# One block for the last three stages, the tower's loads in the first block, and the later stages' weights prepared early

**Profile.** How to read it: one execution, slowest core, us unless ns; L and a number is a source line. 1 busy time by engine, 2 the same in 40 slices (tenths; PEclk the granted TensorE clock), 3 DMA queues, 4 the chain that set the end, 5 groups by cost and what they waited for, 6 DMA issues and landing times. The chain is left out here.

```text
span 2119.6 us, 47057 instructions
## 1 busy us (share of the span) xinstructions
PE 1669.1 (79%) x18662; PEld 829.6 (39%) x18662; DVE 1419.9 (67%) x3471; ACT 932.1 (44%) x1331; POOL 776.1 (37%) x1017
## 2 busy tenths in 40 slices
PE   0766696577887762999938999999989659999998
PEld 0523364355554431344413444444444322222222
DVE  1444568477878752466559999999998336666664
ACT  0034310244444430455505776777767414444443
POOL 0022214467777650433333333344432012222221
PEclk9877798599999985899957999999999859999999
DMA  1000001455555521111123343434433100001000
GB/s 40 1 0 0 0 20 63 123 156 158 164 156 166 149 66 34 26 41 41 26 76 90 111 113 105 114 111 112 114 99 93 34 10 21 21 20 30 21 16 15
DMA packets 166633, 146.15 MB, mean 69 GB/s; under 512 B 92127, under 2 KB 145554, under 8 KB 166418
## 3 DMA queue, kind: packets, MB, share of 16 engines
q1 hardware_dynamic: 157202, 133.69, 22.5%
q0 software_dynamic: 9216, 9.50, 1.6%
HBM read 70.72 MB, written 71.31 MB: 67 GB/s over the span
## 5 line engine op out<-in xcount | busy, mean ns | idle before, releaser
L829 DVE TENSOR_REDUCE a_mx<-a_s 128x4 f32<-128x1024 f32 x256 | 309.6, 1219 | 10.1 <-PE a_s L997 5.6
L931 ACT ACTIVATE a_pr<-a_t 128x1024 f32<-128x1024 f32 x256 | 261.9, 1023 | 106.1 <-PE a_t L1044 66.0
L2411 DVE TENSOR_TENSOR f_act<-f_act,f_pg 128x1024 f32<-128x1024 f32 x128 | 156.1, 1219 | 129.8 <-ACT f_act L2466 105.0
L2466 ACT ACTIVATE f_act<-f_ph,f_b 128x1024 f32<-128x1024 f32 x128 | 139.4, 1115 | 63.9 <-PE f_ph L2531 63.8
L2055 DVE SCALAR_TENSOR_TENSOR f_g<-f_pl,f_nt,f_gate 128x512 f32<-128x512 f32 x128 | 90.2, 747 | 90.4 <-PE f_pl L2143 90.4
L765 POOL TENSOR_TENSOR a_parts<-a_rest,a_parts 128x512 bf16<-128x512 f32 x32 | 36.9, 1152 | 309.0 <-ACT a_parts L907 309.0
L2531 PE MATMUL f_ph<-f_xT,f_w 64*128 64x512 f32 x512 | 148.3, 656 | 0.0
L1062 PE MATMUL a_o<-a_pr,a_va 128*32 128x256 f32 x2048 | 141.6, 395 | 6.0 <-DVE a_hout L862 6.0
L2556 PE MATMUL f_py<-f_act,f_w 128*64 128x512 f32 x512 | 139.0, 621 | 0.4 <-DVE f_act L2411 0.4
L997 PE MATMUL a_s<-a_kst,a_qst 48*128 48x256 bf16 x1024 | 103.4, 283 | 39.1 <-DMA a_qst<-slots 24.5
L2095 ACT ACTIVATE f_h<-f_pl,f_t,f_s 128x512 f32<-128x512 f32 x128 | 92.6, 773 | 75.5 <-PE f_pl L2131 75.5
(11 more groups left out here) (419 smaller groups left out, 3641.2 us busy)
## 6 DMA issues: line engine op xcount, KB each, us to landing
slots<-a_parts SPq DMA_DIRECT2D x128, 192.0 KB
a_kst<-slots SPq DMA_DIRECT2D x128, 192.0 KB
a_qst<-slots SPq DMA_DIRECT2D x128, 192.0 KB
slots<-a_parts SPq DMA_DIRECT2D x128, 128.0 KB
slots<-a_parts SPq DMA_DIRECT2D x128, 64.0 KB
f_hin<-h_attn SPq DMA_DIRECT2D x32, 256.0 KB, 3.2
h_tower<-lg SPq DMA_DIRECT2D x16, 256.0 KB, 2.0
a_hin<-h_tower POOLq DMA_DIRECT2D x32, 128.0 KB, 5.4
```

The lines of the kernel that those rows point to most:

```text
L829: nc.vector.tensor_reduce(mx[g % 2][:, t, :, 2 * c:2 * c + 2], f, AX.X, ALU.max) \
L931: nc.scalar.activation(pr[g % 2][:, s, :, :].rearrange("p h n -> p (h n)"), banks(tchunk), ACT.Exp).then_inc(sem("p"), 1)
L2411: nc.vector.tensor_tensor(act2[e % 2][:, :, :], act1[e % 2][:, :, :], pg[:, :, :], ALU.mult) \
L2466: nc.scalar.activation(act1[e % 2][:, :, :].rearrange("p q n -> p (q n)"), ph[e % 2][:, :, :].rearrange("p q n -> p (q n)"), ACT.Gelu, bia ...
```

**Timings so far.**

| what | before |
|---|---|
| time, median of 3 runs | 2118.96 us (2116.41 to 2120.04) |
| the profiled execution: its time, its span | 2121.99 us, 2119.6 us |
| busy: TensorE, VectorE, ScalarE, GpSimd | 79%, 67%, 44%, 37% of the span |
| mean granted TensorE clock | 0.904 |
| attention weights: TensorE's first matmul | 19.59 us |
| tower: TensorE's first matmul | 52.48 us |
| `ffn0_gate`: first load | 797.83 us |
| `ffn0`: first expert matmul | 851.82 us |
| `attention1`: first scores | 1104.38 us |
| `ffn1`: first choice of experts | 1719.09 us |

**Computes.**

```python
h = tok_tower(x)      # embeddings, chunk mixing, 3 message rounds, logits    -> h0
h = h + attn0(norm(h))  # windows of 64, 8 heads of 8, softmax, projection    -> h1
h = h + ffn0(norm(h))   # gate from the mean over the batch:
                        #   feat = mean(x, 0); w = softmax(feat @ Wr + br)
                        #   8 experts of two BN layers and Wo, summed with w  -> h2
h = h + attn1(norm(h))  # relative position table, 8 heads, exact softmax     -> h3
h = h + ffn1(norm(h))   # 8 experts with gelu, the two largest logits gate    -> out
```

**Patch.** The block for the constants is gone; the identity is made by GpSimd and the constants by VectorE in the attention weights' block. There ScalarE also issues the tower's 29 loads. The table of the second attention (`hank`) is fetched there, but no longer awaited: its reversal goes into `attention0`, its transposes into `ffn0`'s start.

The loads for both ffn stages are issued by SyncE in the tower's block. Their folds (batch norm scales, products with `Wo`, the gamma and beta terms, bfloat16 parts of `b2`) are placed between iterations of `attention0`'s pipeline, with that stage's PSUM bank for the weights (`tchunk`).

`ffn0_gate`, `ffn0`, `attention1` and `ffn1` become one block with shared PSUM banks (three of 4 KB per partition, two of 2 KB) and shared buffers of the two ffn stages. Each stage's pipeline is a generator, so that single steps of the next can be placed in the tail of the one before.

```diff
 def attention_weights(...):
-                    sp.dma_start(hank1[:, n, :], bass.AP(dram_ext.tensor, h * EXT, [[1, P], [1, P]])) \
-                        .then_inc(sem("bT"), 16)
+                    sp.dma_start(given.hank[:, n, :], bass.AP(dram_ext.tensor, h * EXT, [[1, P], [1, P]])) \
+                        .then_inc(given.sem("hank"), 16)
+
+            @block.scalar
+            def _(act):
+                tower.loads(act)
+
+            @block.gpsimd
+            def _(pool):
+                nc.gpsimd.memset(K.ident[:, :], 0.0).then_inc(sem("ident"), 1)
...
             @block.vector
             def _(dve):
+                nc.vector.memset(K.onesD[:, :], 1.0 / D)
+                nc.vector.memset(K.mhalf[:, :], -0.5)
+                nc.vector.memset(K.eps[:, :], EPS)
+                given.zeros()
...
-                dve.wait_ge(sem("bT"), 16 * HEADS)
-                step(nc.vector.tensor_copy(A1.biasS[:, :, :], hank1[:, :, ::-1]))
...
 def chunk_tower(...):
             @block.sync
             def _(sp):
-                ld = sem("loaded")
-                sp.wait_ge(sem("vrow0"), 1)
...
+                later.loads(sp)
...
 def attention0(...):
-                                          "tally": tally}, NPR)
+                                          "tally": tally}, NPR, {2: lambda: later.powers(pool)})
...
-                in_order(ORDER0["DVE"], stages, NPR)
+                in_order(ORDER0["DVE"], stages, NPR, {2: lambda: later.columns(dve, tchunk), 3: lambda: later.scales(dve),
+                                                   4: lambda: later.folded(dve, tchunk)})
...
+                        if n == 0:
+                            pe.wait_ge(later.sem("folded"), 2)
...
-                in_order(ORDER0["PE"], stages, NPR)
+                in_order(ORDER0["PE"], stages, NPR, {0: lambda: later.turned(pe, tchunk), 1: lambda: later.products(pe, tchunk)})
...
+def later_weights(nc, ctx, a, K, F, G):
...
+    def scales(dve):
+        step = W.step
+        dve.wait_ge(sem("bnr"), 2)
+        for s, t, scale, col in ((F.s1, F.t1, sc1, col1), (s2, t2, sc2, col2)):
...
+    def products(pe, tchunk):
+        t = tchunk[:, 1, :]
+        pe.wait_ge(sem("dg"), 2 * NPAIR + NE)
...
 def ffn0(...):
+    def sync(sp, ahead):
...
+            if b == NBLK - 1:
+                advance(ahead, 5)
...
+    def tensor(pe, att, ahead):
...
+        att.turn_bias(pe)
+        turn(0)
+        gate.tensor(pe)
+        first(0, 0)
+        for b in range(NBLK):
+            for p in range(NPAIR):
...
+                if b == NBLK - 1:
+                    advance(ahead, 1)
+        third(NBLK - 1, NPAIR - 1)
+        advance(ahead, 1)
+        tail(NBLK - 1)
...
+def last_three(nc, K, A1, F, G, W, slots, h1, h2, h3, h_out):
...
+            @block.sync
+            def _(sp):
+                steps = att.sync(sp)
+                f0.sync(sp, steps)
+                drain(steps, {33: lambda: f1.early_loads(sp)})
+                f1.sync(sp)
...
+            @block.vector
+            def _(dve):
+                steps, last = att.vector(dve), f1.vector(dve)
+                f0.vector(dve, att, steps)
+                drain(steps, {33: next(last)})
+                for _ in last:
+                    pass
...
+            @block.tensor
+            def _(pe):
+                steps, last = att.tensor(pe), f1.tensor(pe)
+                f0.tensor(pe, att, steps)
+                drain(steps, {34: next(last), 35: next(last)})
+                for _ in last:
+                    pass
```

More of the change, by code:

```diff
@@ L604, with in_turn @@
 NSLOT = len(SPREAD)
-def in_order(order, stages, count):
+def in_turn(order, stages, count):
     most = max(ahead for _, _, ahead in order)
@@ L611, in in_order, with advance, drain @@
     for k in range(-most, count - least):
-        for name, u, ahead in order:
-            if 0 <= k + ahead < count:
-                stages[name](k + ahead if u is None else 2 * (k + ahead) + u)
+        turn = [(name, u, k + ahead) for name, u, ahead in order if 0 <= k + ahead < count]
+        for i, (name, u, n) in enumerate(turn):
+            stages[name](n if u is None else 2 * n + u)
+            yield k, i == len(turn) - 1
+def advance(steps, n):
+    for _ in range(n):
+        next(steps)
+def drain(steps, beside=None):
+    beside = dict(beside or {})
+    for k, last in steps:
+        if last and k in beside:
+            beside.pop(k)()
+    assert not beside, beside
+def in_order(order, stages, count, beside=None):
+    drain(in_turn(order, stages, count), beside)
 ORDER1 = {
@@ new lines, in one, with sb @@
+    def one(n, shape, dt=F32):
+        return ctx.enter_context(nc.sbuf_tensor("a1_" + n, shape, dt))
+    def sb(n, k, shape, dt=F32):
+        return [one(f"{n}{u}", shape, dt) for u in range(k)]
+    hin = sb("hin", 4, [P, T, V])
+    stat, mv, rstd = sb("stat", 2, [P, T, 6]), sb("mv", 2, [P, T, 2]), sb("rstd", 2, [P, 2, T])
+    xn, xT = sb("xn", 2, [P, T, V]), sb("xT", 2, [P, 2, P])
+    parts, rest = sb("parts", 2, [P, 3, NTP], BF16), sb("rest", 2, [P, NTP])
+    qst, kst = sb("qst", 3, [P, NA, NTP], BF16), sb("kst", 3, [P, NA, NTP], BF16)
@@ new lines, in attention1 @@
+    va = sb("va", 4, [P, T, HEADS, VW])
+    mx, m2 = sb("mx", 2, [P, Q, 2, NA]), sb("m2", 2, [P, Q, 2, 2, NA], BF16)
+    mT = sb("mT", 2, [2 * HEADS, NU], BF16)
+    pr = sb("pr", 2, [P, 4, NA, NU])
+    oT, rs = sb("oT", 2, [P, 2, NU]), sb("rs", 2, [P, Q, HEADS])
+    on, onT = sb("on", 2, [P, Q, V]), sb("onT", 2, [P, P])
+    hres, hout = sb("hres", 3, [P, T, V]), sb("hout", 4, [P, Q, V])
+    bias3 = one("bias3", [P, 3, HEADS, P], BF16)
+    biasT, brest = (pr[1][:, s, :, :].rearrange("p h n -> p (h n)").rearrange("p (h m) -> p h m", m=P) for s in range(2))
@@ new lines, in attention1, with toks, banks @@
+    pair3, low3, twice = one("pair3", [P, HEADS, P], BF16), one("low3", [P, 2, 2, P], BF16), one("twice", [P, 64], BF16)
+    chunk, tchunk, fb, ob = ps.wide[0:2], ps.wide[2], ps.front, ps.back
+    hi_v = h_in.rearrange("(b t p) e -> b p t e", p=P, t=T)
+    ho_v = h_out.rearrange("(g t p) e -> g p t e", p=P, t=Q)
+    half = [slice(64 * q, 64 * q + 64) for q in range(2)]
+    def toks(g):
+        return slice((g % 2) * NU, (g % 2) * NU + NU)
+    def banks(c):
+        return c[:, :, :].rearrange("p b n -> p (b n)")
@@ new lines, in sync, with spread, stage, fetch @@
+    def sync(sp):
+        def spread(r):
+            def stage(p):
+                sp.wait_ge(sem(("part0", "mid", "low")[r]), p + 1)
+                if r == 0 and p >= 2:
+                    sp.wait_ge(sem(f"stack{(p - 2) % 3}"), 64 * ((p - 2) // 3 + 1))
+                for qk in range(2):
+                    at = [n for n, pair in enumerate(SPREAD) if pair[qk] == r]
+                    step = at[1] - at[0] if len(at) > 1 else 1
+                    sp.dma_start(slots[p % 2, qk, at[0]:at[-1] + 1:step, :, :].rearrange("n r t -> r n t"),
+                                 parts[p % 2][64 * qk:64 * qk + 64, r, :].unsqueeze(1)
+                                 .broadcast_to([64, len(at), NTP])).then_inc(sem(f"slots{p % 2}"), 16)
+            return stage
+        def fetch(qk):
+            dst = (qst, kst)[qk]
+            def stage(p):
+                sp.wait_ge(sem(f"slots{p % 2}"), 96 * (p // 2 + 1))
+                if p < 3:
+                    sp.wait_ge(sem("ones"), 3)
+                else:
+                    sp.wait_ge(sem("t_ps"), 8 * (p - 2))
+                for q in range(2):
+                    sp.dma_start(dst[p % 3][64 * q:64 * q + QR, :, :],
+                                 slots[p % 2, qk, :, 32 * q:32 * q + 32, :]
+                                 .rearrange("n (d a) t -> n d (a t)", a=NA)).then_inc(sem(f"stack{p % 3}"), 16)
+            return stage
+        def store(g):
+            sp.wait_ge(sem("hout"), g + 1)
+            sp.dma_start(ho_v[g], hout[g % 4][:, :, :]).then_inc(sem(f"stored{g % 4}"), 16)
+        return in_turn(ORDER1["SP"], {"spread0": spread(0), "spread1": spread(1), "spread2": spread(2),
+                                "fetch_q": fetch(0), "fetch_k": fetch(1), "store": store}, NPR)
@@ new lines, in pads, with bias_turned, bias_parts @@
+    def pads(dve, u):
+        nc.vector.memset(va[u][:, :, :, :], 0.0).then_inc(sem("pad"), 1)
+        dve.wait_ge(sem("pad"), 2 * u + 1)
+        nc.vector.memset(va[u][:, :, :, 0:1], 1.0).then_inc(sem("pad"), 1)
+    def bias_turned(dve):
+        for c in range(2):
+            dve.wait_ge(sem("biasT_ps"), c + 1)
+            nc.vector.tensor_copy(biasT[:, 4 * c:4 * c + 4, :].rearrange("p h m -> p (h m)"), chunk[1][:, c, :]) \
+                .then_inc(sem("biasT"), 1)
+    def bias_parts(dve):
+        dve.wait_ge(sem("biasT"), 2)
+        link = Chain(dve, sem("bias"))
+        link(nc.vector.tensor_copy(bias3[:, 0, :, :], biasT))
+        link(nc.vector.tensor_tensor(brest, biasT, bias3[:, 0, :, :], ALU.subtract))
```

(87 more changed lines are left out.)

2302 lines of the change are left out of this document (1108 added, 1194 removed).

**Estimate beforehand.** The prediction took the kernel to be bound at four places by chains between stages, not by an engine: 21 + 29 + 33 + 33 - 8 = 108 us saved, so 2119 - 108 = 2011 us, range 1990 to 2038.

**After the run.** Run time went down by 3.5%.

The changed kernel took 2044.09 us (median of 4 runs, 2038.57 to 2051.58), the kernel before 2117.68 us beside it (4 runs, 2115.73 to 2120.04). The ratio is 0.9654, with a 95% interval of 0.962 to 0.9689: faster by 73.6 us. The profiled execution took 2041.95 us with a span of 2039.8 us, so the two traces differ by 2119.6 - 2039.8 = 79.8 us. That is the sum to be explained line by line; the 6 us between it and the medians are the scatter of single executions.

The account below looks back on a forecast made before the run.

Parts of the forecast that it names:

- 21 us at the start: TensorE's waits before the tower: 16.5 us for its loads and about 4.5 for the bias table to land would go.
- 29 ahead of `ffn0`: Between first attention and ffn0: parameter loads and folds, 797.83 to 826.96 us, move into earlier stages, saving 29 us.
- 33 ahead of `ffn1`: Second attention to ffn1, 33.8 us: loads, norm, transposes and logits run before the drain's end, saving 33 us.
- The gap between `ffn0` and the second attention: 38.6 us: first pairs' projection, slots and fetches run inside ffn0's last block; 33 us counted as saved.
- some 4 us of work: In ffn0's last block: TensorE, busy there, gains this work from the second attention's first pairs.
- The folds: In the first attention's fill: in-order waits among TensorE, VectorE and GpSimd, some 18 us partly hidden, cost 8 us.
- The rival that the prediction named: In-order steps block neighbours' tail and fill; boundaries give nothing back, folds cost full 18 us: 2137 us; chance slower 0.02.

**Why the prediction was right in its direction and wrong in its size.**

**The main cause of the measured outcome.** The kernel became 73.6 us faster (2117.68 to 2044.09 us, ratio 0.9654), because four stretches in which a chain of loads, norms and folds ran between two stages were emptied: 20.7 us at the start, 30.2 us between the first attention and `ffn0`, 30.4 us between `ffn0` and the second attention, 33.6 us between that and `ffn1`, by the starts of the first work on either side in the two traces. With 0.8 us in the tower and 3.8 us at `ffn1`'s start these are 119.5 us. The steps that were moved out of the gaps cost 39.6 us where they were put: 4.2 in the first attention (7.5 lost in its fill, 3.3 won by the scatter of its steady part), 18.2 in `ffn0`, 12.1 in the second attention and 5.1 after the last output. 119.5 - 39.6 is 79.9, the difference of the two spans. The forecast was 108 us won and 2011 us, with a range of 1990 to 2038 us; the measured time lies 6 us above it.

**Three of the four gaps gave what was forecast.** Forecast were 21 us at the start, 29 ahead of `ffn0` and 33 ahead of `ffn1`; the traces show 20.7, 30.2 and 33.6. The reading behind it held: at those places no engine was the limit, and what the chains waited for could be done earlier. At the start the sum is nearer than its parts: 16.5 us were counted for the loads and 4.5 for the bias table that was no longer awaited, and they gave 14.7 and 6.0.

**The gap between `ffn0` and the second attention was counted too high.** Of its 38.6 us 33 were to be won net of some 4 us of work put into the tail of `ffn0`, so that some 1.6 us would be left. 8.2 us are left, 6.12 of them TensorE's wait for the fetch of the first pairs: 30.4 us were won, and 21.0 net of the 9.4 us by which the tail grew.

**The folds were right.** They were counted at 8 us in the first attention's fill, by the engines that wait for each other in order. The fill grew by 7.5 us; with the folds in a block of their own it took 54.56 instead of 63.18 us, 8.6 us less. The whole kernel took 2045.19 us that way, in one run, so this is not where the forecast was missed. The mechanism is borne out; that the size was met so closely is partly luck, since no row gave how much of the 18 us that the folds took before would be hidden.

**What failed is the step that priced the steps inserted into neighbours.** The prediction said that TensorE "gains some 4 us of work" in `ffn0`, and that loads, norm, transposes and logits of `ffn1` "now run before the drain's end: 33 us", at no cost for the drain. It counted at most the time an inserted step keeps an engine busy, and not the time for which an engine that works in order stands in front of it. Four costs, some 36 us together, took the place of those 4 us; the last of them comes from no inserted step, but was not in the sum either:

- The bias table of the second attention, split and stacked on VectorE in two bursts in the middle of `ffn0`, was not in the sum at all. In the trace VectorE is busy without a gap for 7 us, TensorE waits 3.72 us at its end, and two intervals between outputs are 18.31 and 17.68 us instead of 12.94: 10.1 us. Cut into ten pieces those intervals were 12.94 again; but the pieces cost 6.8 us in later blocks, most of it where they ran beside a busy GpSimd, so that 2041.34 us was measured.
- The tail of `ffn0` was mis-sized: its last two intervals grew from 12.35 and 5.25 to 19.49 and 7.48 us, 9.4 us. Half of that is time in which TensorE is busy, 4.9 us, near the 4 us counted; the other half is waiting that was not. With the steps taken out of it the intervals were 12.35 and 5.24, but the second attention then began later, and the kernel took 2050.02 us: the steps are worth their place, some 5 us net, at more than twice the price.
- The drain of the second attention lost some 11 us to one misplaced norm. TensorE came to the turn of `ffn1`'s first block 6.3 us before GpSimd had normalized it, with ready work behind it, and the granted clock was 0.55 and 0.59 in this stretch and the next. With VectorE's part of the norm one iteration earlier the wait was gone, the clock was 1.00 to the last output of that stage, and the drain was 11.0 us shorter; the median of the kernel was 2039.1 us.
- At the end five clearings, each with a barrier, take 8.9 us from the last output on, where one took 3.8. With one clearing for all it was 4.5 us.

The rival that the prediction named was this mechanism: in-order steps that block the neighbour's tail and fill. It was given as a way to be slower, with the gaps giving nothing back; it took a third of the gain (39.6 of 119.5 us) and belonged in the sum.

With the pieces, the early norm and the single clearing together the kernel took 2034.11 us, 10 us less than the change. Each of the four costs is thus shown by its own stretch of the trace; the totals, which differ by 5 to 10 us at a scatter of about as much, bear them out only together. Left open is what of the remaining shortfall could be had: the tail of `ffn0` in another order, and the first interval of the second attention's drain, 12.55 us where it was 9.23 and 11.24 in two profiles of the kernel before, were not tried.

**What to carry to other kernels.**

Filling a gap between two stages with the next stage's first steps gives about the length of the gap, less a fetch that still has to land (8.2 of 38.6 us here); what has to be counted against it is, for every inserted step, how long its engine will stand in front of it while work behind it is ready. So trace the chain of the inserted work through all engines, place each engine's part behind the point at which its input will be there (a norm one iteration earlier was worth 11 us of trace), and keep bursts off the engine that feeds TensorE; pieces of a burst help only where they do not run into another engine's work (3.2 of 10.1 us here). After such a change compare the intervals between outputs inside the stages, not only the gaps.

**What the runs showed of the hardware that was not expected.**

Small VectorE copies became 3.6 to 7 times as long beside GpSimd. The copies between bfloat16 tiles that took 0.29 and 0.17 us with GpSimd idle took 1.06 us beside a GpSimd operation of 1.04 us, 1.51 us beside a GpSimd DMA issue of 1.62 us, and 1.22 us beside an operation of 1.29 us; each ended about 0.1 us after it. In the burst of the change a subtract with both inputs in SBUF took 1.95 us and a cast 1.64 us beside GpSimd; the next subtract, with GpSimd done, took 1.23 us, and the same cast in the kernel before, with GpSimd idle, 0.70. The Trainium skill says in "SBUF — State Buffer", under "Who interferes with whom", that VectorE and GpSimd share a pair of ports that one of them holds for a whole instruction, that a copy or a cast can take it, and that a VectorE instruction with two SBUF inputs contends with a GpSimd one that reads SBUF. The trace agrees in the copies, the cast and the subtract, by the times above; that a copy also waits for a DMA issue of GpSimd (1.51 us) is measured here.

A wait of 6.3 us of TensorE cost more than itself: the granted clock fell to 0.55 in the 7 us with 1.57 us of work, and was still 0.59 in the 9 us after them, in which TensorE was busy for 8.36 us. A transpose of 128 x 128 there took 0.42 us, and 0.33 us in the run whose clock stayed at 1.00. Not every fall there belongs to the wait: from 1606 to 1614 us, before the wait, the clock was 0.79, with TensorE busy for 6.33 of the 8 us.

The steady part of the first attention, the same work in every run, took between 352.97 and 363.01 us in eight profiles, with 356.25 and 363.01 in the two of the unchanged kernel. What sets it stays open.
